# A reordered transformer block: loads in pieces, finer units in the convolution stage, new unit orders on four engines

## The chip, the cores and the metric

The kernel runs on the eight cores of one Trainium2 chip. Each core takes one sequence of the batch (512 rows of 128 values) and runs the whole network on it; the cores exchange nothing. The metric is device time in microseconds (us) of the slowest core. A core has five engines that run their own instruction streams and meet at semaphores: TensorE (PE in the profile; its weight loads are PEld), VectorE (DVE), ScalarE (ACT), GpSimd (POOL) and SyncE (SP), which here only issues DMAs.

## The reference

All in float32, `x` is 8 x 512 x 128:

```python
x = x + hyena(_layernorm(x))       # gated long convolutions, order 2
x = x + local_attention_ffn(_layernorm(x))   # 2 layers, 8 heads, window 64, then a gated FFN of width 341
x = x + attention(_layernorm(x))   # one head, scores masked by a product with tril
x = x + experts(_layernorm(x))     # 8 experts of width 256, top 2 by softmax gate

# hyena:
p = (einsum('bld,de->ble', x, proj_w) + proj_b).reshape(B, L, 3, D)
v = p[:, :, 0, :]
for stage in range(2):
    vf = rfft(v, n=512, axis=1)
    ff = rfft(filter_time[stage], n=512, axis=1)
    v = irfft(vf * ff, n=512, axis=1) * p[:, :, stage + 1, :]
```

## The kernel before, in words

**Units and orders.** The work of a core is cut into units, such as `hyT` (transpose), `spec` (spectrum of a filter) or `qkv` (one projection of one 128-row tile). Each of four engines has a written order of units in `PROGRAM`; on TensorE each unit also names the PSUM bank or banks that it writes (`cvB.01`). An engine runs its units strictly in that order and waits inside a unit for the semaphores of its inputs. The keys of a unit come in a fixed sequence (`KEYS_OF`): the first `qkv` is layer 0, tile 0, keys; then queries, then values. Below, `qkv032` means layer 0, tile 3, values (0 is queries, 1 keys, 2 values), `kr020` is layer 0, tile 2, queries. A unit that takes a bank waits until the bank's last reader has finished.

**Convolution stage (`hy*`, `spec`, `cv*`).** The rows are normalised (`lnA`, `lnB`), transposed (`hyT`), summed and subtracted with their mirror (`bf` on VectorE) and projected (`hyV` gives the value, `hyG` the gates of both stages, in two halves). A bias is added by a matmul with one row (`ones` or `fours` times `proj_b`) ahead of the projection. The transform of a filter is `spec` (eight matmuls for a stage), the forward transform of the data `cvA`, the product with the spectrum VectorE's `cvB`, the inverse transform TensorE's `cvB`, its assembly and the product with the gates `cvC`, and the input of the second stage `cvI`. After the second stage `hyO` turns two tiles round, and `xadd` adds the result to `x`: for each pair of tiles one addition of two SBUF operands (`x<-x,arena` in the profile, L1014) and one with a PSUM operand (`x<-ps,x`).

**Weights.** Everything is loaded into SBUF by a few DMAs, which SyncE issues at the start in the order of the packs: permute, filters, dft, rope, attn0, ffn0, attn1, ffn1, l1, experts. ScalarE issues half of `x`, then mix (`proj_w`) and row (`proj_b`). Weight matrices are multiplied as a high and a low part: `split` on ScalarE rounds a piece of 512 columns (`w_hi`), and `split` on GpSimd subtracts (`w_lo`, L1360). GpSimd's order begins `lnA lnA split split split rope0 split split split lnA lnA`: three pieces of attn0's `wqkv0`, two multiplications for the rotary tables (L1349), two pieces of ffn0, one of attn1, and only then the power of -0.5 for the second normalisation (`lnA`, L1365).

**Fillers.** A `warm` unit is two matmuls on a zero tile (L521, 256 columns); there are 72.

**Attention and later.** For each tile and n: `qkv`, squares (`sq`), their sums (`ssq`), the rotation (`rope` on VectorE), an addition (`rsum`) and a scaling (`kr`) on GpSimd, transposes (`qkt`), then scores (`sim`), maxima (`mx`), exponentials (`ex`), transposes (`pt`), `av`, division (`nrm`), `ot`, `wo`. `sh`, `fl`, `fT`, `w1`, `w2` are the FFN; `zT`, `l1p`, `sc`, `av1` the last attention; `gate`, `gT`, `gb`, `exA`, `exB` the experts.

Of the kernel before, what the change touches and what calls it, by code (L numbers as in the profile page):

```python
# [81 lines left out]
def packs_of(i):  # L82
# [3 lines left out]
    rolled = lambda v: np.concatenate([v[DH // 2:], v[:DH // 2]])  # L86
    packs = {
# [41 lines left out]
def joined(pack):  # L129
# [9 lines left out]
WARM, WARM_EACH = 72, 2  # L139
# [3 lines left out]
    "warm": [(n,) for n in range(WARM)], "hyT": [()], "bf": [()], "hyV": [()], "sd": [()], "hyG": [(0,), (1,)], "spec": [(0,), (1,)],  # L143
# [14 lines left out]
        warm.0 warm.1 warm.2 warm.3 warm.4 warm.5 warm.6 warm.7 warm.0 warm.1 warm.2 hyT.34 warm.5 warm.6 warm.7 warm.0  # L158
        hyV.12 spec.3 cvA.5 hyG.6 cvB.01 hyG.2 warm.3 warm.5 spec.0 warm.7 cvA.3 warm.5 cvB.40 warm.5 warm.3 warm.1
        warm.4 warm.5 warm.3 warm.1 warm.4 warm.5 hyO.3 warm.0 warm.7 warm.1 warm.4 warm.5 warm.2 warm.6 warm.0 warm.7  # L160
        warm.1 warm.4 warm.5 xT.2 warm.6 qkv.3 qkv.0 xT.7 qkv.1 qkv.4 qkv.5 qkv.6 qkv.2 qkv.3 qkv.1 qkt.7 warm.6 qkv.0
        qkt.6 sim.74 qkv.5 qkv.6 qkt.1 qkt.2 pt.7 pt.3 sim.14 av.27 qkt.0 qkt.3 warm.2 pt.1 sim.20 pt.3 warm.5 warm.4
        ot.7 av.51 qkt.4 wo.3 qkt.7 ot.5 sim.21 wo.4 pt.3 sh.6 pt.7 warm.5 pt.0 warm.4 warm.2 warm.5 pt.1 av.43 fT.2
        av.57 ot.0 w1.1 w1.6 w1.4 ot.3 wo.2 wo.5 sh.0 w2.7 warm.1 xT.6 warm.3 warm.2 warm.5 warm.4 fT.1 qkv.7 qkv.3
        w1.2 w1.5 w1.0 qkv.4 qkv.6 w2.1 qkv.7 xT.2 qkt.5 qkv.0 qkv.3 qkv.1 qkt.6 qkv.4 qkt.2 qkv.0 sim.75 qkt.3 qkv.6
        sim.12 qkv.3 qkt.7 qkt.0 pt.5 pt.1 sim.76 pt.0 pt.2 av.51 av.02 ot.5 warm.1 pt.7 ot.0 wo.1 qkt.2 wo.5 qkt.0
        sh.1 sim.34 pt.2 warm.5 warm.0 av.67 fT.5 pt.0 pt.2 ot.3 w1.1 w1.6 w1.4 av.75 warm.0 w2.2 ot.1 wo.6 wo.3 warm.4
        warm.0 warm.7 zT.5 sh.2 l1p.16 sc.40 warm.3 fT.7 warm.5 warm.1 warm.6 warm.3 warm.2 warm.5 warm.1 warm.6 warm.3
        warm.2 w1.0 w1.4 w1.5 zT.1 w2.6 exA.3 exA.2 exA.7 exA.0 gate.4 zT.5 exB.1 l1p.63 exA.2 sc.70 exB.5 gT.4 exA.6
        gb.2 exB.4 exA.2 exB.3 exB.0 exA.7 exB.1 exB.6 zT.2 exB.5 gate.4 exA.3 exA.7 exA.0 exB.2 exA.1 exA.6 exA.5 gT.4  # L170
        exB.3 exA.7 gb.0 exB.1 exB.6 exA.4 exB.5 exB.0 exB.2 exB.3
    """,
    "scalar": """
        hyT sd spec cvB split masks split split spec split split cvB split split split split split split xT sq sq xT rn
        vc sq vc sq rn rn qkt sq rn qkt sq vc rn sq ex ex qkt qkt pt pt rn sq ex qkt qkt ex rn pt pt rn ot ex qkt vc
        qkt ot split ex ex ex pt pt pt pt split fT split ot w1 w1 ot w1 xT fT sq sq w1 w1 w1 rn sq rn sq xT vc vc rn
        qkt sq sq rn qkt qkt rn rn sq qkt ex sq ex ex qkt qkt ex pt pt pt pt ex rn ot rn ot vc vc qkt split qkt ex pt
        pt ex ex fT pt w1 pt w1 w1 ot ot zT l1p sc fT w1 w1 w1 zT exA exA exA exA zT l1p gate exA gT sc exA exA exA zT
        exA exA exA gate exA exA gT exA exA exA
    """,  # L180
    "vector": """
        lnA lnA lnB lnB bf sd cvB cvC cvI cvB cvC xadd lnA xadd lnB lnA xT lnB ssq rope xT ssq rope ssq rope ssq rope
        ssq rope mx mx rope ssq rope mx ssq nrm mx rope ssq nrm mx mx nrm nrm wo mx wo mx sh fl nrm nrm fT nrm nrm w1
# [4 lines left out]
    """,
    "gpsimd": """
        lnA lnA split split split rope0 split split split lnA lnA rsum kr rsum kr rsum rsum kr kr rsum rsum kr kr split  # L190
        rsum rsum kr kr split split split split split sh split split fl sh fl rsum kr rsum rsum kr kr rsum kr rsum rsum
# [1233 lines left out]
```

## Time and profile before

| what | value |
|---|---|
| time, median of 3 runs | 175.68 us (175.47 to 176.16) |
| time of the profiled execution | 175.53 us |
| spans of its cores | 171.9 to 172.9 us |
| time around the span (175.53 - 172.9) | 2.6 us |
| TensorE busy | 160.7 us, 93% |
| VectorE, ScalarE, GpSimd busy | 120.7, 111.5, 69.5 us |
| matmuls | 1532, of which 144 are fillers |

A page of the profile sums one core; other views take any core. The page printed here is that of a core with a span of 172.7 us, and the views are those of core 0 (172.9 us) where they name no other. "Busy" counts a matmul until its modelled end, so that overlapping matmuls make TensorE look fuller than it is; the column PEld tells how its weight loads follow each other. An idle time is put down to the semaphore that came last.

### The profile page before, as it was taken

The page shows a single profiled execution, that of the slowest core. Times are in us where ns is not written, and L with a number is a line of the kernel's source. Part 1 is how long each engine was busy: PE and PEld are TensorE (multiplying, and loading weights), DVE is VectorE, ACT ScalarE, POOL GpSimd, SP SyncE. Part 2 cuts the span into 40 slices and gives each one's busy share as a digit, 9 for nine tenths or more (in the row PEclk, how much of TensorE's full clock was granted, in tenths as well). Part 3 has the DMA queues.
Part 4 walks back from the last instruction along what each step waited for, and adds up shares of the span by engine and source line. Part 5 has one row for each costly group of instructions (what it writes and reads, how often), then busy time and mean ns, then how long its engine had stood idle before and what let it go on. Part 6 is the DMA issues. An engine that isn't in the chain of part 4 may idle for free.

```text
span 172.7 us, 4332 instructions; the slowest of 8 cores (171.9 to 172.9 us)
## 1 busy us (share of the span) xinstructions
PE 160.7 (93%) x1532; PEld 141.3 (82%) x1532; DVE 120.7 (70%) x408; ACT 111.5 (65%) x291; POOL 69.5 (40%) x76
## 2 busy tenths in 40 slices
PE   6999988798899999989989999999998899999993
PEld 6988888576668989978947779878977798999992
DVE  4623939789989647557999966465586747988273
ACT  2120266178999999906899999896248377725630
POOL 0300199318998993831399944240131010010000
PEclk9999999999999999999999999999999999999999
DMA  6899999305020010000014000400000000001000
GB/s 137 216 301 316 313 337 325 147 0 123 21 46 0 4 31 4 4 4 0 0 25 104 0 0 4 96 0 4 2 0 0 6 0 0 0 4 32 0 0 30
DMA packets 3814, 11.38 MB, mean 66 GB/s; under 512 B 465, under 2 KB 1746, under 8 KB 3410
## 3 DMA queue, kind: packets, MB, share of 16 engines
q1 hardware_dynamic: 3376, 10.79, 21.8%
q10 hardware_dynamic: 418, 0.33, 0.8%
q8 instruction: 12, 0.20, 0.5%
q14 instruction: 8, 0.07, 0.1%
HBM read 8.99 MB, written 0.26 MB: 54 GB/s over the span
## 4 chain that ended last, share of the span: by engine, by line
PE 59%; DVE 13%; DMA 10%; ACT 9%; issue 3%; POOL 2%; SPq 1%; DVEq 0%; ACTq 0%
DMA pack_attn<-in_attn 10%; PE ps L792 9%; PE ps L687 4%; PE ps L672 4%; PE ps L648 4%; PE ps L501 4%; PE ps L498 4%; PE ps L658 4%; PE ps L499 4%; PE ps L626 3%; PE ps L724 3%; ACT spectra L913 3%; PE ps L633 2%; PE ps L494 2%; PE ps L680 2%
## 5 line engine op out<-in xcount | busy, mean ns | idle before, releaser
L521 PE MATMUL ps<-still 128*128 128x256 f32 x144 | 24.7, 316 | 1.5 <-DVE qT L1007 1.5
L521 PEld LDWEIGHTS ps<-still 128*128 128x128 f32 x144 | 20.7, 212 | 1.6 <-DVE qT L1007 1.5
L1365 POOL TENSOR_TENSOR rs<-rs,neg_half 128x2 f32<-128x2 f32 x8 | 5.5, 694 | 35.2 <-DVE rs L1014 35.1
L991 ACT ACTIVATE pack_experts<-ps,pack_experts 128x256 f32<-128x256 f32 x32 | 12.6, 475 | 8.9 <-PE ps L501 6.7
L913 ACT ACTIVATE spectra<-ps,peak 128x128 f32<-128x128 f32 x64 | 18.2, 399 | 0.2
L792 PE MATMUL ps<-pack_experts 128*128 128x128 f32 x128 | 16.1, 276 | 0.0
L792 PEld LDWEIGHTS ps<-pack_experts 128*128 128x128 f32 x128 | 15.2, 192 | 0.7 <-issue 0.5
L1403 POOL TENSOR_TENSOR t<-t,ss 128x512 f32<-128x512 f32 x12 | 12.4, 1040 | 5.9 <-ACT ss L878 5.7
L1360 POOL TENSOR_TENSOR wqkv_lo<-pack_attn,wqkv_hi 128x512 fp32r<-128x512 f32 x6 | 7.6, 1275 | 15.1 <-ACT wqkv_hi L826 15.1
L1180 DVE TENSOR_REDUCE peak<-ps 128x4 f32<-128x512 f32 x16 | 10.6, 683 | 4.0 <-PE ps L648 4.0
L1146 DVE TENSOR_REDUCE ss<-sq 128x8 f32<-128x512 f32 x16 | 10.7, 677 | 0.7 <-ACT sq L863 0.6
L491 PE MATMUL ps<-wqkv_hi,hT_hi 128*128 128x512 f32 x24 | 10.5, 437 | 0.6 <-ACT hT_hi L850 0.6
L1332 DVE SCALAR_TENSOR_TENSOR x<-ps,lg,x 128x128 f32<-128x128 f32 x32 | 9.7, 345 | 1.9 <-PE ps L792 1.2
L813 ACT ACT_TABLE_LOAD x7 | 9.0, 1283 | 2.5 <-issue 2.4
L863 ACT ACTIVATE sq<-ps 128x512 f32<-128x512 f32 x16 | 9.5, 598 | 1.7 <-PE ps L494 1.5
L494 PE MATMUL ps<-wqkv_hi,hT_lo 128*128 128x512 f32 x24 | 9.8, 409 | 0.4 <-DVE hT_lo L1014 0.3
L1397 POOL TENSOR_TENSOR t<-t 128x512 f32<-128x512 f32 x8 | 10.2, 1280 | 0.0
L658 PE MATMUL ps<-pack_permute,spectra 128*128 128x128 f32 x64 | 9.7, 277 | 0.3 <-ACT spectra L913 0.2
L498 PE MATMUL ps<-zT_hi,e_w_hi 128*128 128x256 f32 x32 | 9.7, 304 | 0.0
L648 PEld LDWEIGHTS ps<-arena,qT 64*64 64x64 f32 x256 | 6.9, 133 | 3.2 <-ACT qT L901 2.5
L492 PE MATMUL ps<-wqkv_lo,hT_hi 128*128 128x512 f32 x24 | 9.5, 395 | 0.0
L923 ACT COPY pT<-ps 128x512 f32<-128x512 f32 x16 | 9.0, 635 | 0.6 <-PE ps L658 0.6
(216 smaller groups left out, 472.1 us busy)
## 6 DMA issues: line engine op xcount, KB each, us to landing
pack_experts<-in_experts SPq DMA_DIRECT2D x1, 2120.0 KB, 26.8
vskew<-arena SPq DMA_DIRECT2D x14, 130.0 KB, 2.3
pack_attn<-in_attn SPq DMA_DIRECT2D x1, 1280.0 KB, 17.2
pack_ffn<-in_ffn SPq DMA_DIRECT2D x2, 601.0 KB, 19.4
pack_attn<-in_attn SPq DMA_DIRECT2D x1, 1152.0 KB, 19.8
pack_filters<-in_filters SPq DMA_DIRECT2D x1, 768.0 KB, 7.6
pack_dft<-in_dft SPq DMA_DIRECT2D x1, 704.0 KB, 9.8
pack_rope<-in_rope SPq DMA_DIRECT2D x1, 640.0 KB, 12.0
```

Of the source, the lines that this page charges most:

```text
L491: mm(o, acts[0], weights[0], start=True, stop=False)
L494: return mm(o, acts[1], weights[0], start=False, stop=True)
L498: mm(o, weights[0], acts[0], start=True, stop=False)
L521: last = mm(o[:, 0:CP], still[:, 0:P], still[:, 0:CP], start=True, stop=True)
L648: last = mm(o[par][q, j * FRAME:j * FRAME + n_keys], qT[ring(stage, key)][d, j, q], keys, start=False, stop=j == HEADS // 2 - 1)
L658: last = tr(o[:, j * P:(j + 1) * P], src[:, par, j, :], ident)
L792: last = mm(o[:, n * D:(n + 1) * D], eh[ring("exA", key, 4)][:, c, n * P:(n + 1) * P], w["e_w2"][:, e, c, :], start=c == 0, stop=c == EH / ...
L913: last = activation(pr[g][:, par, j, :], o[:, j * FRAME:(j + 1) * FRAME], ACT.Exp, bias=peak[:, g, par, j:j + 1])
L991: activation(eh[ring("exA", key, 4)][:, c, :], bank(stage, key, "h")[:, c * CP:(c + 1) * CP], ACT.Relu, bias=w["e_b1"][:, e, c:c + 1]).the ...
L1146: v.reduce_sum(ss[:, g4, 0, of_heads], sq[:, of_heads, :], AX).then_inc(sem["ss"], 1)
L1180: v.tensor_reduce(peak[:, g, par, :], bank("sim", (l, t), par).rearrange("p (j k) -> p j k", k=FRAME), AX, ALU.max, negate=True).then_inc( ...
L1403: g_.tensor_tensor(t1[g4][:, n, :, :], t1[g4][:, n, :, :], ss[:, g4, 2, of_heads].unsqueeze(2).to_broadcast([P, HEADS, DH]), ALU.mult).the ...
```

## The change

The first loads are cut. Filters come in two pieces: the taps of stage 0 with the whole transform matrix `filt`, and the taps of stage 1. `proj_w` leaves ScalarE's queue and comes as two loads on SyncE's, the columns of the value (`mixV`) and those of the gates (`mixG`). The dft pack comes as `fwd` (4 x 128 columns) and the rest. The order on SyncE's queue is now `x`, permute, filters, mixV, mixG, fwd, dft, taps1, rope, attn0 and so on. Each user waits for its piece alone.

The bias products become a unit `hyB` with three keys (the value, and each half of the gates). `spec` becomes four units of half a stage. Both `hyG` stand behind the first inverse transform, and their bias products stand ahead of it. All orders and bank numbers are new; the fillers are 71.

```diff
-        "filters": {"taps": i["L0_attn_filter_time"].reshape(...), "filt": c["filt"]},
+        "filters": {"taps0": taps[:, 0], "filt": c["filt"], "taps1": taps[:, 1]},
...
-BESIDE = ("mix", "row")
+FILT0 = TAPS * D // P + 4 * TAPS
+LOADS = {
+    "permute": ("permute", 0, 2 * P),
+    "filters": ("filters", 0, FILT0),
+    "mixV": ("mix", 0, D),
+    "mixG": ("mix", D, 3 * D),
+    "fwd": ("dft", 0, 4 * P),
+    "dft": ("dft", 4 * P, 11 * P),
+    "taps1": ("filters", FILT0, FILT0 + TAPS * D // P),
+}
+WHOLE = ("rope", "attn0", "ffn0", "attn1", "ffn1", "l1", "experts")
...
-            for name in packs:
-                if name not in BESIDE:
-                    sp.dma_start(pack_sb[name], pack_dram[name]).then_inc(loaded[name], 16)
+            for name, (pack, c0, c1) in LOADS.items():
+                sp.dma_start(pack_sb[pack][:, c0:c1], pack_dram[pack][:, c0:c1]).then_inc(loaded[name], 16)
+            for name in WHOLE:
+                sp.dma_start(pack_sb[name], pack_dram[name]).then_inc(loaded[name], 16)
...
+                elif stage == "hyB":
+
+                    need("row")
+                    if key[0] == 0:
+                        pe.wait_ge(setup_row, 1)
+                    if key[0]:
+                        o = take(stage, key, "G")
+                        for n in range(2):
+                            mm(o[:, n * ORDER * D:(n + 1) * ORDER * D], ones, w["proj_b"][:, D:], start=n == 0, stop=False)
+                    else:
+                        mm(take(stage, key, "sums")[:, 0:D], fours, w["proj_b"][:, 0:D], start=True, stop=False)
...
                 elif stage == "spec":
 
-                    need("filters")
+                    i, half = key
+                    need("taps1" if i else "filters")
                     o = take(stage, key, "S")
-                    for n in range(4):
+                    for n in range(2):
...
                 elif stage == "cvA":
-                    need("dft")
+                    need("fwd")
```

The heads of the orders before and after, with the keys written out and a run of n fillers as `warm n`:

```
TensorE before
warm11 hyT warm4 hyV spec0 cvA0 hyG0 cvB0 hyG1 warm2 spec1 warm1 cvA1 warm1 cvB1 warm9 hyO warm12 xT00 warm1
qkv001 qkv000 xT01 qkv002 qkv011 qkv010 qkv012 qkv021 qkv020 qkv022 qkt001 warm1 qkv031 qkt000 sim00 qkv030
qkv032 qkt011 qkt010 pt000 pt001 sim01 av00 qkt021 qkt020 warm1 pt010 sim02 pt011 warm2 ot00 av01 qkt031
wo00 qkt030 ot01 sim03 wo01 pt020 sh00 pt021 warm1 pt030 warm3 pt031 av02 ... w200 warm1 xT10 warm4 fT01
TensorE after
warm8 hyB0 warm3 hyT hyB1 spec00 hyV spec01 cvA0 hyB2 cvB0 hyG0 hyG1 spec10 spec11 warm3 cvA1 warm3 cvB1
warm11 hyO warm8 xT00 warm5 qkv001 xT01 qkv000 qkv002 warm2 qkv011 warm1 qkv010 qkv012 qkt001 qkv021 qkv020
qkv022 qkt000 qkv031 sim00 qkv030 warm1 qkt011 qkt010 pt000 pt001 sim01 qkv032 av00 qkt021 qkt020 pt010
pt011 sim02 ot00 av01 qkt031 wo00 qkt030 ot01 sim03 wo01 pt020 sh00 pt021 pt030 pt031 warm2 av02 ... w200
warm3 xT10 warm2 fT01
ScalarE before
... cvB0 split split ... xT00 sq001 sq000 xT01 rn001 vc00 sq011 vc01 sq010 rn000 ... (experts' split 0 behind ot01)
ScalarE after
... cvB0 split split spec spec split ... xT00 sq001 split(experts 0) xT01 sq000 vc00 rn001 rn000 sq011 ...
VectorE before
... cvC1 xadd0 lnA10 xadd1 lnB10 lnA11 xT00 lnB11 ssq001 rope001 xT01 ssq000 rope000 ssq011 rope011 ssq010
rope010 ssq021 rope021 mx000 mx001 rope020 ssq020 rope031 mx010 ...
VectorE after
... cvC1 xadd0 lnA10 xadd1 lnB10 lnA11 xT00 lnB11 rope001 ssq001 ssq000 rope000 xT01 ssq011 ssq010 rope011
rope010 ssq021 ssq020 mx000 mx001 rope021 rope020 rope031 mx010 ...
GpSimd, before and after alike
lnA lnA split split split rope0 split split split lnA10 lnA11 rsum001 kr001 ...
```

Behind these heads the same units stand in slightly other places. Among them, GpSimd's `split` of attn1's second piece moves behind the keys and queries of layer 0, and in the last part `gate`, `sc` and single `exA` and `exB` units change places with their neighbours. Behind `xT10` (with its `warm` units) TensorE's order has 22 fillers before and 21 after.

## Rows read from the trace of the kernel before

**Rows 1.** The page (span, engines), and two lines of the view of cores.

```profile
span 172.7 us, 4332 instructions; the slowest of 8 cores (171.9 to 172.9 us)
...
PE 160.7 (93%) x1532; PEld 141.3 (82%) x1532; DVE 120.7 (70%) x408; ACT 111.5 (65%) x291; POOL 69.5 (40%) x76
...
core 1: 172.7 us, clock 1.000
core 2: 172.9 us, clock 0.998
```

**Rows 2.** Windows, core 0: stretch, length, busy PE, PEld, DVE, ACT, POOL, clock, DMA.

```profile
36.00:50.00 14.00, 12.54 (x93) 9.54 (x92) 13.54 (x29) 12.93 (x39) 10.84 (x10) 1.00 0.26 59
50.00:76.00 26.00, 25.62 (x367) 22.59 (x366) 16.53 (x50) 23.16 (x62) 20.10 (x20) 1.00 0.03 8
...
142.00:173.00 31.00, 28.02 (x229) 26.48 (x227) 20.87 (x94) 14.43 (x37) 0.69 (x1) 1.00 0.03 9
```

**Rows 3.** The chain of waits, core 0: start, length, what.

```profile
12.96 1.16 PE ps L581 x8
14.12 1.06 PE ps L557 x4
15.18 1.06 PE ps L560 x4
...
20.83 1.78 PE ps L569 x16
...
47.48 2.19 ACT spectra L913 x8
```

**Rows 4.** DMA issues of core 0: size, and us from issue to landing.

```profile
pack_experts<-in_experts SPq DMA_DIRECT2D x1, 2120.0 KB, 27.5
...
pack_filters<-in_filters SPq DMA_DIRECT2D x1, 768.0 KB, 9.0
```

**Rows 5.** Windows of core 0 in the loading phase (columns as in rows 2).

```profile
2.00:3.00 1.00, 1.00 (x7) 1.00 (x6) 0.09 (x1) 0.65 (x1) 0.00 (x0) 1.00 0.72 207
...
4.00:5.00 1.00, 1.00 (x6) 1.00 (x6) 0.92 (x8) 0.00 (x0) 0.06 (x1) 1.00 0.57 144
...
8.00:9.00 1.00, 1.00 (x8) 0.77 (x7) 0.97 (x4) 0.37 (x1) 0.00 (x0) 1.00 0.88 260
...
21.00:25.00 4.00, 3.45 (x31) 3.25 (x30) 2.71 (x9) 1.67 (x5) 4.00 (x5) 1.00 0.99 331
```

**Rows 6.** Timeline: GpSimd and VectorE of core 1, and VectorE of core 3.

```profile
21.04 3.75 POOL L1360 TENSOR_TENSOR wqkv_lo<-pack_attn,wqkv_hi 128x512 fp32r<-128x512 f32 x3 [15.07 <-ACT wqkv_hi L826]
...
28.77 1.27 POOL L1360 TENSOR_TENSOR wqkv_lo<-pack_attn,wqkv_hi 128x512 fp32r<-128x512 f32 x1
...
28.58 1.61 DVE L1014 TENSOR_TENSOR x<-x,arena 128x128 f32<-128x128 f32 x1
...
28.95 0.63 DVE L1014 TENSOR_TENSOR x<-x,arena 128x128 f32<-128x128 f32 x1
```

**Rows 7.** Timeline: VectorE of core 0; transpose L610 of cores 0, 1, 2.

```profile
29.49 0.29 DVE L1014 TENSOR_TENSOR x<-x,arena 128x128 f32<-128x128 f32 x1
...
33.02 0.44 PE L610 MATMUL ps<-pack_permute,y 128*128 128x128 f32 x2
...
32.86 0.44 PE L610 MATMUL ps<-pack_permute,y 128*128 128x128 f32 x2 [0.69 <-DVE y L1042]
...
33.06 0.44 PE L610 MATMUL ps<-pack_permute,y 128*128 128x128 f32 x2
```

**Rows 8.** Timeline of core 0: 24 fillers; a projection unit and the next.

```profile
29.95 2.94 PEld L521 LDWEIGHTS ps<-still 128*128 128x128 f32 x24
...
38.55 0.39 PE L491 MATMUL ps<-wqkv_hi,hT_hi 128*128 128x512 f32 x1
...
39.25 0.39 PE L491 MATMUL ps<-wqkv_hi,hT_hi 128*128 128x512 f32 x1
```

**Rows 9.** Timeline of core 0: GpSimd's additions for tile 2.

```profile
48.31 2.53 POOL L1397 TENSOR_TENSOR t<-t,pack_dft 128x512 f32<-128x512 f32 x2
```

More of the change, by code:

```diff
@@ L142 @@
     "lnA": NORMS, "lnB": NORMS,
-    "warm": [(n,) for n in range(WARM)], "hyT": [()], "bf": [()], "hyV": [()], "sd": [()], "hyG": [(0,), (1,)], "spec": [(0,), (1,)],
+    "warm": [(n,) for n in range(WARM)], "hyT": [()], "bf": [()], "hyB": [(0,), (1,), (2,)], "hyV": [()], "sd": [()], "hyG": [(0,), (1,)],
+    "spec": [(i, half) for i in range(ORDER) for half in range(2)],
     "cvA": [(0,), (1,)], "cvB": [(0,), (1,)], "cvC": [(0,), (1,)], "cvI": [(1,)], "rope0": [()], "hyO": [()], "xadd": EACH_PAIR,
@@ L157 @@
     "tensor": """
[L158 to L171, printed above, removed]
+        warm.0 warm.1 warm.2 warm.3 warm.4 warm.5 warm.6 warm.7 hyB.0 warm.1 warm.2 warm.3 hyT.45 hyB.6 spec.7 hyV.1
@@ L176 @@
[L176 to L179, printed above, removed]
+        hyT sd spec spec cvB split split spec spec split split masks split cvB split split split split split split xT
@@ L250 @@
     "warm": [("F", "warm_ps", 1)],
-    "hyV": [("sums", "sd_sums", 1), ("diffs", "sd_diffs", 1)],
-    "hyG": [("G", "cv_out", 1)],
-    "spec": [("S", "spec_sb", 2)],
+    "hyV": [("diffs", "sd_diffs", 1)],
+    "hyG": [],
+    "spec": [("S", "spec_sb", 1)],
     "cvA": [("X", "cv_m2", 1)],
@@ L282, in banks_of @@
         return [("inner", "cvZ_sb", 1), ("outer", "cv_in", 1)]
+    if stage == "hyB":
+        return [("G", "cv_out", 1)] if key[0] else [("sums", "sd_sums", 1)]
     if stage == "qkv":
@@ L304, in free_key @@
         return key[:2]
-    return {("hyG", "cv_out"): (ORDER - 1,), ("hyO", "x1"): (PAIRS - 1,), ("cvB", "cv_in"): (1,)}.get((stage, event), key)
+    return {("hyB", "cv_out"): (ORDER - 1,), ("hyB", "sd_sums"): (), ("hyO", "x1"): (PAIRS - 1,), ("cvB", "cv_in"): (1,)}.get((stage, event), key)
 PLAN = plan_banks(program_of("tensor"), banks_in("tensor"))
@@ L550, in _ @@
                     half = key[0]
-                    need("mix")
-                    need("row")
-                    pe.wait_ge(setup_row, 1)
                     pe.wait_ge(sem["hyT_sb"], n_of("hyT_sb", (), half + 1))
-                    o = take(stage, key, "G")
-                    for n in range(2):
-                        mm(o[:, n * ORDER * D:(n + 1) * ORDER * D], ones, w["proj_b"][:, D:], start=n == 0, stop=False)
+                    need("mixG")
+                    o = bank("hyB", (half + 1,), "G")
                     for n in range(2):
@@ L585, in _ @@
                     pe.wait_ge(sem["cv_m1"], n_of("cv_m1", key))
+                    need("dft")
                     z = {q: take(stage, key, tag)[:, n * D:(n + 1) * D]
@@ L832, in _ @@
                 elif stage == "spec":
+                    i, half = key
                     act.wait_ge(sem["spec_ps"], n_of("spec_ps", key))
-                    for n in range(2):
-                        copy(spec_s[:, key[0], n, :], bank(stage, key, "S")[:, n * 2 * D:(n + 1) * 2 * D]).then_inc(sem["spec_sb"], 1)
+                    copy(spec_s[:, i, half, :], bank(stage, key, "S")[:, 0:2 * D]).then_inc(sem["spec_sb"], 1)
                 elif stage == "cvB":
```

70 lines of the change are left out of this document (40 added, 30 removed).

## The prediction

> **What bounds the kernel now.** I read the cores first, then the chain of waits, then windows by stage, and last the timelines of single cores around the point where the first stage hands over. The slowest core sets the time; core 2 spans 172.9 us and core 1 172.7 [rows 1]. The granted clock is 1.00 in every window shown [rows 2], so the clock plays no part in the sum. TensorE is busy for 93% of the span [rows 1], and from 50 to 76 us for 25.62 of 26 us [rows 2]: there it is the bound, with ScalarE close behind (23.16). From 36 to 50 us the bound is VectorE, 13.54 of 14 us [rows 2]. At the end, from 142 to 173 us, TensorE is busy for 28.02 of 31 us [rows 2].
>
> The front is another matter. The chain runs over a load, the forward transform at 12.96 us, then over the gates' bias products and the gates (1.06 us each) that stand between it and the inverse transform, and at 20.83 us over a filter spectrum [rows 3]. These are the things that the change moves.
>
> But a second chain runs beside it, and the chain view of core 0 doesn't show it. On core 1 GpSimd begins the splits at 21.04 us, when attn0 has landed and ScalarE has cast the first piece, and works without a gap until 28.77 + 1.27 = 30.04 us [rows 6]. The first addition of `xadd` there, two operands in SBUF, 128 x 128, begins at 28.58 us and takes 1.61 us; on core 3 it takes 0.63 us, on core 0, where GpSimd had finished, 0.29 [rows 6, 7]. On core 1 it ends 0.15 us behind GpSimd's run, and it did not get in at 28.77, where one GpSimd instruction ended and the next began [rows 6]. So `xadd` waits for GpSimd's whole run if it comes before the run's end. The transpose `xT00` (L610) of core 1 is then at 32.86 us, 2.82 us behind the end of the run, hardly before those of core 0 (33.02) and core 2 (33.06) [rows 7]. This run begins with the landing of attn0, and its units are alike before and after the change.
>
> **The change part by part: the front on TensorE.** Filters landed 9.0 us after their issue [rows 4], that is at 10.7. In their place 0.64 MB must land instead of 0.77, and mix (0.19 MB), which ran beside them, comes behind them: 0.32 MB less, at 0.26 MB per us [rows 5] some 1.2 us, so 9.4 to 9.5. Then come two half spectra (half of 1.78 us each [rows 3], 0.9) and `hyV` (eight records, as the transform's 1.16 [rows 3], 0.9 when it follows other work): the transform starts at 12.2 instead of 12.96, if `fwd` has landed; it ends 0.46 + 0.13 MB before the old dft pack did, so it has. Before, 15.18 + 1.06 = 16.24 us was the end of the gates, and only then the inverse transform began [rows 3]. After, it needs the product of VectorE, about 1.2 us behind the transform's start plus 0.7, or the bias `hyB2` of 1.06 [rows 3] behind the transform's 1.16, whichever is later: 12.2 + 2.2 = 14.4 at the most. That is 1.8 us sooner. The gates then stand behind the inverse transform and take their two times 1.06 us there, beside the assembly `cvC`; the second spectrum, 1.78 us, follows them instead of standing between `cvC` and `cvA1`, with three filler units more. I take 1.9 us for `hyO` and `xadd`, bounds 0.7 (only the bias products leave the path) and 2.3. SyncE issues four DMAs more, each some 0.45 us; the largest load's data comes much later than its issue, so I take nothing for them. TensorE now waits for the row of the bias behind eight fillers, and `hyT` is queued behind that wait; a delay of up to half a microsecond there ends ahead of the filters' landing.
>
> **The handover.** `xadd` would be ready at 29.49 - 1.9 = 27.6 us on core 0 and at 26.7 on core 1. On core 1 GpSimd runs until 30.04. So there nothing is gained, and `xT00` stays at 32.86; on core 0 and core 2 the old 33.0 falls to their own runs' ends. The slowest core therefore gains 33.06 - 32.86 = 0.2 us, if the weights land as before. They won't quite: value columns, gate columns and taps1 (0.33 MB) now come in rows of 512 or 1024 bytes on the queue ahead of attn0. In the window in which `x` comes in 512-byte rows the engines moved 207 GB/s, later 331 [rows 5]; 0.33 MB takes 1.6 or 1.0 us, so 0.6 later; half of it I take, 0.3, as mix and filters were not in long rows only. Bounds are nothing, and at 144 GB/s [rows 5] 1.3 us. The term is -0.2 + 0.3 = +0.1 us (-1.4 to +1.1). In the Trainium skill the page DMA: Bandwidth & Descriptors, in its part on measured bandwidth, holds transfers under 64 KB to be dominated by descriptors, with 138 GB/s at 64 KB; by that rate of another path, 0.33 MB would take 2.4 us, an estimate on its side of 1.4 us late.
>
> **36 to 50 us.** Rotation of the first keys now precedes their sums, ScalarE casts a piece of the experts between the squares of keys and queries (it needs the experts, landed 27.5 us after an issue at 6.7 [rows 4], 34.2 us; the squares end a little later), and the first maxima come ahead of the rotation of `020` and `021`. Before, `ex000` begins at 47.48 us, 14.46 behind `xT00` on core 0 [rows 3, 7]. Counting VectorE's units after by their own lengths I come to the same start, with one rotation more pending. I take 0; the cast costs 0.6 if ScalarE has no slack.
>
> **50 to 76 us.** Behind `pt001` TensorE has 7 filler units up to `w200`, after it 2. A filler matmul costs 2.94 / 24 = 0.12 us, a unit 0.245 [rows 8]: -1.2 us. `qkv032` comes behind `pt001` instead of ahead of it, and one such unit is 39.25 - 38.55 = 0.70 us [rows 8]. Sum -0.5 us. ScalarE, the next busiest (23.16 of 26 [rows 2]), loses a cast here too, so it doesn't hold TensorE back. Bounds: -1.2, and 0 if ScalarE's chain is the real one.
>
> **Behind.** 21 filler units instead of 22 stand behind `xT10`, and the rest are swaps of neighbours. `w1002` ahead of `wo02`, `sc` ahead of `fl`, `gate` ahead of an `exA`: each has cover in TensorE's queue, which is nearly full (28.02 of 31 us [rows 2]). I take 0, bounds -0.6 and +0.6, some two units either way.
>
> **Sum.** +0.1 - 0.5 = -0.4 us on the profiled execution's 175.53 us gives 175.1 us. The median is 0.15 us above that execution, so 175.2 us, 0.3% faster.
>
> **The rivals.**
>
> *The lock opens between instructions.* If `xadd` got in at the first end of a GpSimd instruction, the 1.9 us would carry to `xT00`: 175.68 - 1.9 - 0.5 = 173.3 us. Against it stands core 1, whose addition passed such an end [rows 6]. For it, or for half of it, speaks that the landing of attn0 differs by core, and a run of the program in which the latest core gets it 1 us sooner gives 174.2 by the same sum. In the Trainium skill SBUF, State Buffer, in its part on who interferes with whom, says that a VectorE instruction with two SBUF inputs and a GpSimd instruction that reads SBUF share a port, which the first to start holds for its whole instruction while the other fully blocks. By that rule the wait would end with one GpSimd instruction, at most 1.3 us; this trace agrees on the block and shows 1.61 us. Chance of the whole case 0.18.
>
> *The middle gains more.* `xT00` as forecast, but the new orders close more of the gaps from 50 us on: 175.68 + 0.1 - 1.2 - 0.3 = 174.3 us. Nothing in the rows speaks for more than the fillers. Chance 0.10.
>
> *The rotations come too late (the other side).* `020` and `021` are rotated behind the first maxima. Before, GpSimd starts the additions for them at 48.31 us [rows 9], 15.3 behind `xT00`. After, VectorE has sums and maxima of tile 0 until 15.0 and then 1.4 us for each rotation: the additions begin at 16.5, 1.2 us later, and `qkt020` with them. If TensorE and ScalarE can't fill this from `qkv032` and earlier `pt` units, the stretch from 50 to 76 us loses 1.2 instead of winning 0.5: 175.68 + 0.1 + 1.2 = 177.0 us. It decides from a delay of 0.8 us on. Against it: `qkv032`, 0.70 us, now stands just ahead of `av00` and `qkt020`. Chance 0.13.
>
> *The small loads push the weights.* attn0 lands 1.3 us later, GpSimd's run ends 1.3 later on every core, and `xT00` is at 34.2: 175.68 + 1.1 - 0.5 = 176.3 us. The low rates of rows 5 speak for it, the small share of small rows against it. Chance 0.11.
>
> **How the numbers follow.** The forecast has a chance of 0.48, with a range of its own of 174.6 to 176.0. A measurement of this kernel tells a difference from 0.5% on, 0.9 us, so faster is under 174.8 and slower over 176.6 us. Faster: 0.18 + 0.10 + 0.06 of the forecast = 0.34. Slower: 0.13 + 0.03 of the loads' case + 0.01 = 0.17. The rest, 0.49, is the same. The range that leaves out no more than 2 in 10 goes from 173.5 (most of the first rival) to 176.8 (all of the last rival, the lower part of the third).
>
> **What the profile of the changed kernel would show.** `cvA0` at about 12.2 us and the inverse transform 2 us behind it; `hyG` behind it. On most cores an `x<-x,arena` addition of over 1 us that ends 0.15 us behind GpSimd's last `wqkv_lo`, and L610 some 2.8 us behind that end: this is the step that carries the forecast. If the addition takes 0.29 us at 27.6 us, the first rival holds. `ex000` 14.5 us behind L610; `w200` 0.5 us nearer to it than before. The forecast would be wrong if attn0's landing moved by more than half a microsecond, or if GpSimd's run had a gap into which the addition fits.

## The result, and the profile after

The changed kernel is 0.8% slower. Its undisturbed executions took 176.40, 176.87 and 177.31 us, those of the kernel before 175.09 to 176.16; the ratio is 1.0083, 95% interval 1.0045 to 1.0121. The forecast was 175.2 us, 0.3% faster, with a range of 173.5 to 176.8; the median lies just outside it. (Executions in which a whole die ran at a lower clock, and a few that took over 1.5% more than the fastest of their kernel, are left out here and below.)

The page, which sums a late core, has 1.2 us more span and 2.7 us more of busy TensorE than before [rows 1], for two matmuls less:

```profile
span 173.9 us, 4331 instructions; the slowest of 8 cores (170.7 to 173.9 us)
...
PE 163.4 (94%) x1530; PEld 143.3 (82%) x1530; DVE 120.3 (69%) x408; ACT 111.2 (64%) x291; POOL 69.8 (40%) x76
```

More busy time for fewer instructions points to slower ones. The first load is not late: on core 0 the filters land 7.5 us after their issue at 1.73 us instead of 9.0 [rows 4]:

```profile
pack_experts<-in_experts SPq DMA_DIRECT2D x1, 2120.0 KB, 24.5
...
pack_filters<-in_filters SPq DMA_DIRECT2D x1, 640.0 KB, 7.5
```

The view of cores of the profiled execution shows where to look. Before, the eight spans lay within one microsecond [rows 1]. After:

```profile
core 0: 171.1 us, clock 1.000
core 1: 173.0 us, clock 0.990
core 2: 173.9 us, clock 1.000
core 3: 173.5 us, clock 1.000
core 4: 170.7 us, clock 1.000
core 5: 173.9 us, clock 1.000
core 6: 173.9 us, clock 1.000
core 7: 173.7 us, clock 1.000
```

Two cores have gained 1.8 and 1.6 us, six have lost 0.3 to 2.0. The other two executions show the same two groups (170.2 to 171.6, and 173.2 to 174.9) on other cores. Each core seems to draw, and the metric takes the worst of eight. An average over cores would show hardly anything.

The timeline of TensorE on an early core (0) and a late one (6), first 16 us. Columns: start, length, instruction; L535 is a filler matmul, L559 and L557 are bias products with one row (`1*128`), L587 a half spectrum, L599 the forward transform.

```profile
1.46 3.78 PE L535 MATMUL ps<-still 128*128 128x256 f32 x16 [1.46 <-DVE qT L1025]
5.73 0.98 PE L535 MATMUL ps<-still 128*128 128x256 f32 x6
7.85 1.13 PE L557 MATMUL ps<-qT 1*128 1x256 f32 x4
9.24 1.16 PE L587 MATMUL ps<-pack_filters 128*128 128x128 f32 x8 [0.27 <-DMA pack_filters<-in_filters]
...
12.03 1.06 PE L599 MATMUL ps<-arena,pack_dft 128*128 128x128 f32 x8
```

```profile
1.46 3.78 PE L535 MATMUL ps<-still 128*128 128x256 f32 x16 [1.46 <-DVE qT L1025]
5.17 0.79 PE L559 MATMUL ps<-qT 1*128 1x128 f32 x2
5.89 1.65 PE L535 MATMUL ps<-still 128*128 128x256 f32 x6
8.75 2.07 PE L557 MATMUL ps<-qT 1*128 1x256 f32 x4
10.75 2.08 PE L587 MATMUL ps<-pack_filters 128*128 128x128 f32 x8
```

The same instructions take twice as long on core 6: four bias products 2.07 us against 1.13, a half spectrum 2.08 against 1.16. That is TensorE's lower level (1.2 GHz) against the higher (2.4). The first 16 fillers run slow on both cores, 3.78 us. On core 0 the next six are fast; on core 6 the clock does not rise before about 14 us, although TensorE never pauses. The column of the granted clock reads 1.00 there all the same. One window of core 6, inside that half spectrum (columns as in [rows 2]):

```profile
11.00:12.00 1.00, 1.00 (x6) 1.00 (x7) 0.00 (x0) 0.00 (x0) 0.00 (x0) 1.00 1.07 383
```

So the lengths tell the level at the start, and the column shows a fall only once the clock has risen. Core 1 has such a fall, 0.50 from 12 to 14 us, behind its bias products and a wait for the filters.

What the late cores lose at the front stays to the end. The first transpose (L629, before L610 [rows 7]) and the rest behind it:

```profile
31.35 0.44 PE L629 MATMUL ps<-pack_permute,y 128*128 128x128 f32 x2 [1.32 <-DVE y L1060]
```

```profile
34.20 0.44 PE L629 MATMUL ps<-pack_permute,y 128*128 128x128 f32 x2 [0.89 <-DVE y L1060]
```

Core 0 (first) ends at 171.1, core 6 at 173.9: both 139.7 us behind the transpose. Before it was 139.8 to 139.9 on all eight.

On the early cores the block of `xadd` is there. GpSimd and VectorE of core 0:

```profile
27.24 1.29 POOL L1378 TENSOR_TENSOR wqkv_lo<-pack_attn,wqkv_hi 128x512 fp32r<-128x512 f32 x1
```

```profile
27.40 1.28 DVE L1032 TENSOR_TENSOR x<-x,arena 128x128 f32<-128x128 f32 x1
```

The addition is ready at 27.40, 2.1 us sooner than before [rows 7], ends at 28.68, 0.15 behind GpSimd's 28.53, and the transpose starts 2.82 us behind 28.53.

### The profile page after: what moved, and what is told of

Its sections match the earlier page's. It is cut to its first block, busy times and chain, and to the rows that moved or that the text cites. A ratio compares the mean times of both kernels' runs of the same rounds, so it can differ in the third digit from the quotient of the medians.

```text
span 173.9 us, 4331 instructions; the slowest of 8 cores (170.7 to 173.9 us)
## 1 busy us (share of the span) xinstructions
PE 163.4 (94%) x1530; PEld 143.3 (82%) x1530; DVE 120.3 (69%) x408; ACT 111.2 (64%) x291; POOL 69.8 (40%) x76
## 4 chain that ended last, share of the span: by engine, by line
PE 69%; DVE 14%; ACT 6%; issue 4%; DMA 2%; POOL 2%; ACTq 0%; DVEq 0%
PE ps L811 8%; PE ps L706 4%; PE ps L691 4%; PE ps L667 4%; PE ps L645 4%; PE ps L512 3%; PE ps L515 3%; PE ps L677 3%; PE ps L513 3%; PE ps L535 3%; PE ps L587 3%; PE ps L508 3%; PE ps L743 2%; DMA qT<-in_row 2%; PE ps L699 2%
## 5 line engine op out<-in xcount | busy, mean ns | idle before, releaser
L535 PE MATMUL ps<-still 128*128 128x256 f32 x142 | 24.1, 315 | 1.5 <-DVE qT L1025 1.5
L535 PEld LDWEIGHTS ps<-still 128*128 128x128 f32 x142 | 20.7, 211 | 2.2 <-DVE qT L1025 1.5
L691 PEld LDWEIGHTS ps<-vskew,pT 128*64 128x64 f32 x128 | 8.0, 138 | 2.4 <-ACT pT L941 1.9
L691 PE MATMUL ps<-vskew,pT 128*64 128x65 f32 x128 | 9.0, 224 | 0.8 <-ACT pT L941 0.8
```

The source lines that it names most:

```text
L535: last = mm(o[:, 0:CP], still[:, 0:P], still[:, 0:CP], start=True, stop=True)
L691: last = mm(o[q, j * (DH + 1):(j + 1) * (DH + 1)], weights[:, par, j, q], values[:, t, 2 * j + par, :], start=True, stop=True)
```

## The experiments

The changed kernel was timed in one group and the experiments in five more, each against the kernel before on the same chip; a ratio is estimated over all undisturbed executions of both and need not be that of the two medians. "Cores late" is the share of all cores of the undisturbed executions with a span over 173.2 us.

| kernel | undisturbed median, us | before, us | ratio (95%) | cores late |
|---|---|---|---|---|
| changed | 176.87 | 175.18 | 1.0083 (1.0045 to 1.0121) | 54% |
| e1 | 176.02 | 175.10 | 1.0047 (1.0017 to 1.0078) | 28% |
| e2 | 175.91 | 175.10 | 1.0034 (1.0001 to 1.0066) | 24% |
| e3 | 177.10 | 175.10 | 1.0110 (1.0073 to 1.0146) | 42% |
| e4 | 176.19 | 175.10 | 1.0062 (1.0033 to 1.0091) | 39% |
| e5 | 176.36 | 175.24 | 1.0045 (1.0002 to 1.0089) | 42% |
| e6 | 176.90 | 175.24 | 1.0058 (1.0023 to 1.0094) | 36% |
| e7 | 177.01 | 175.24 | 1.0093 (1.0048 to 1.0138) | 77% |
| e8 | 177.20 | 175.24 | 1.0101 (1.0058 to 1.0143) | 28% |
| e9 | 175.46 | 175.15 | 1.0022 (0.9971 to 1.0072) | 23% |
| e10 | 174.38 | 175.15 | 0.9956 (0.9929 to 0.9982) | 0% |
| e11 | 174.63 | 175.15 | 0.9956 (0.9927 to 0.9986) | 2% |
| e12 | 175.51 | 175.15 | 1.0010 (0.9976 to 1.0044) | 10% |
| e13 | 174.05 | 175.20 | 0.9924 (0.9875 to 0.9974) | 0% |
| e14 | 174.90 | 175.20 | 0.9968 (0.9929 to 1.0008) | 0% |
| e16 | 173.74 | 175.30 | 0.9905 (0.9865 to 0.9945) | 0% |

The kernel before has 3 to 4% late cores in each of the five groups of experiments. A core on which the clock falls, but whose span stays under 173.2 us, does not count as late.

**e1, the bias product behind the fillers.**

```diff
-warm.5 warm.6 warm.7 hyB.0 warm.1 warm.2 warm.3 hyT.45 hyB.6 spec.7
+warm.5 warm.6 warm.7 warm.1 warm.2 warm.3 hyB.0 hyT.45 hyB.6 spec.7
```

> The changed kernel with one unit moved: the value's bias product hyB0 stands behind all eleven filler units of the start instead of behind eight. Theory C (clock): in the changed kernel fillers and transforms of the first 14 us run at half rate on the late cores (six fillers take 1.65 us there and 0.98 on core 0), because one-row products stand where fillers stood before the clock had risen; with eleven units in a row the clock is up on every core before hyT, as in the kernel before. Then all cores look like the early ones of the changed kernel: L629 at 31.1 to 31.6 us, spans 170.7 to 171.6, time about 174.0 us, ratio to before 0.992. Rival S (splits): the late cores are late because the third split of attn0 waits for ScalarE behind the copies of the second spectrum (GpSimd idle for 1.46 us there) or because small loads push attn0; moving a bias product changes nothing, the spans keep two groups, 170.7 to 171.6 and 173 to 175, time 176.4 to 177.3, ratio 1.008. If hyB1, also one-row products, holds the clock down by itself, some cores stay late.

Some of it came: the ratio fell from 1.0083 to 1.0047 (the intervals overlap) and the late share from 54% to 28%. In the profiled execution the clock is up by 7.1 us on all eight cores, and then falls again on five. Core 0, TensorE and windows (columns as in [rows 2]):

```profile
7.88 1.19 PE L557 MATMUL ps<-qT 1*128 1x256 f32 x4
9.12 2.08 PE L587 MATMUL ps<-pack_filters 128*128 128x128 f32 x8
```

```profile
7.00:8.00 1.00, 0.65 (x4) 0.48 (x5) 0.31 (x3) 0.37 (x1) 0.00 (x0) 1.00 0.94 252
8.00:9.00 1.00, 1.00 (x4) 0.54 (x4) 0.97 (x3) 0.23 (x1) 0.00 (x0) 0.91 1.13 343
9.00:10.00 1.00, 0.95 (x5) 0.88 (x5) 0.54 (x2) 0.15 (x1) 0.00 (x0) 0.50 0.93 303
```

Here TensorE waits for hardly anything between the bias products, which end at 9.07, and the half spectrum at 9.12, and the clock falls just before 9 us. It had waited 0.38 us ahead of them, inside `hyT`, so this core alone does not part rows from waits. Rival S, which let the late cores be late by their splits or loads, had forecast no change of the late share, and the lengths on the late cores speak against it; e10 below closes it.

**e3 and e8, the kernel before without and with one-row fillers.**

```diff
-warm.5 warm.6 warm.7 warm.0 warm.1 warm.2 hyT.34
+warm.5 warm.6 warm.7 hyT.34
```

> The kernel before with eight filler units at the start instead of eleven, nothing else. Theory C in the form that the time filled ahead of hyT matters: on cores where the clock has not risen when the fillers end (at about 5.2 us), TensorE is idle until hyT at 6.3 us and the transposes and the next fillers run at half rate; cvA0 then comes up to 3 us later on those cores, spans fall in two groups, 172 to 173 and 174 to 175, time 176 to 177.5, ratio 1.00 to 1.01. In the form that only the one-row products matter: nothing changes, 175.3, ratio 1.000.

```diff
+deep = 1 if 8 <= key[0] <= 10 else P
-    last = mm(o[:, 0:CP], still[:, 0:P], still[:, 0:CP], start=True, stop=True)
+    last = mm(o[:, 0:CP], still[0:deep, 0:P], still[0:deep, 0:CP], start=True, stop=True)
```

> The kernel before with its filler units 8, 9 and 10 (six matmuls just ahead of hyT) made from one row of zeros instead of 128: same number, same columns, same time, nothing else changed. Theory R: on the cores whose clock has not risen by then it rises late, as with eight fillers in e3: spans in two groups, 172 to 173 and 174 to 175, time 176.5 to 177.3, ratio 1.010. If only whether TensorE is busy matters: as before, 175.1, ratio 1.000.

Both make the old kernel 1.0 to 1.1% slower. In e3 idle time takes the fillers' place, in e8 work on one row. On cores 1 and 2 of e8 the 22 matmuls of the start take 5.36 us, and eight full fillers from 7.94 us on still take 1.95 and 2.00 us (1.2 at the higher clock): the rise is late there. On cores 6 and 7, the slowest two, the clock had risen and falls between 8 and 9 us. Core 6 of e8:

```profile
8.07 1.78 PE L522 MATMUL ps<-still 128*128 128x256 f32 x8
...
10.50 2.08 PE L547 MATMUL ps<-pack_mix,arena 128*128 128x128 f32 x8
```

```profile
8.00:9.00 1.00, 1.00 (x8) 1.00 (x8) 0.65 (x2) 0.00 (x0) 0.00 (x0) 0.70 0.78 273
9.00:10.00 1.00, 1.00 (x5) 0.78 (x5) 0.86 (x3) 0.38 (x1) 0.00 (x0) 0.50 1.06 304
```

So the fillers of the start matter for the time, although nothing waits for their results; and work on one row does not stand in for them.

**e5 and e6, the bias rows away from the wait.** In e5 `hyB1` goes behind `cvA0` and four fillers take its place; e6 has eight fillers there.

```diff
-hyT.45 hyB.6 spec.7 hyV.1 spec.2 cvA.3 hyB.4 cvB.01
+hyT.45 warm warm warm warm spec.7 hyV.1 spec.2 cvA.3 hyB.6 hyB.4 cvB.01
```

> The kernel of e1 with hyB1, four one-row products of 1.1 us, moved behind cvA0 (next to hyB2), and four filler units, 1.0 us, in its place ahead of the first half spectrum; the wait for the filters stays as it is. In e1 the clock had risen on all cores, and on five of eight it fell again to 0.50 at about 10 us, behind hyB1 and a wait of 0.6 to 1.6 us for the filters. Theory R (one-row products): the clock fell because one-row products stood ahead of the wait; with full fillers there, as in the kernel before, which waited up to 1.46 us without a fall, it stays up. Then cvA0 is at 12.0 to 13.4 us by the landing of the filters, L629 at 31.1 to 32.0, spans 170.7 to 171.9, time 174.0 to 174.3 us, ratio 0.994. Rival W (waiting): the wait itself lets the clock fall, whatever ran ahead of it; then this kernel is as e1, 176.0 us, with cores at 172.5 to 174.

> The kernel of e5 with eight filler units (2.0 us) ahead of the first half spectrum instead of four, so that TensorE hardly waits for the filters. By theory R and by rival W alike no core's clock falls. The first half spectrum starts at 10.0 to 10.5 us on every core, cvA0 at about 12.9 to 13.4, L629 at about 31.9 to 32.3, spans 171.6 to 172.1, time 174.2 us. If e5 still has late cores and this one has none, W is right; if both have none, R is right and the four more units cost the early cores 0.9 us and the slowest nothing.

The time didn't come, and the traces still speak for R, the reading that one-row products let the clock fall, against rival W, that waiting does. No core's clock falls near the wait for the filters, where five of eight had in e1. Now they fall behind the place to which the bias rows went, where there are eight in a row, in e6 (without a wait) on three cores and in e5 on six. Core 2 of e5:

```profile
12.97 1.99 PE L557 MATMUL ps<-qT 1*128 1x256 f32 x8
14.89 1.98 PE L608 MATMUL ps<-arena,pack_dft 128*128 128x128 f32 x8
```

```profile
14.00:15.00 1.00, 1.00 (x6) 0.61 (x5) 0.43 (x2) 0.00 (x0) 0.00 (x0) 1.00 0.86 307
15.00:16.00 1.00, 1.00 (x5) 1.00 (x6) 0.00 (x0) 0.00 (x0) 0.00 (x0) 0.52 1.11 399
```

TensorE is busy for 1.00 in both windows. The fall moved with the rows.

**e9, bias rows between fillers.** Eleven fillers, then `hyT warm hyB0 warm hyB1 warm warm warm spec`.

> The changed kernel with its start re-ordered: eleven fillers, hyT, then hyB0 and hyB1 spread among five filler units (`warm hyB0 warm hyB1 warm warm warm`) up to the first half spectrum; the one-row products stay, all behind hyT, none next to the wait for the filters. Theory R (a stretch of one-row products lets the clock fall or not rise, although TensorE works): 0.5 us and 1.0 us of them with full fillers on both sides; the trace of e1 had falls after 1.1 us of them on five of eight cores, so falls become rarer and may not vanish. Without falls: first half spectrum at 10.5 us on all cores, L629 at 31.9 to 32.3, spans 171.6 to 172.1, time 174.2 us. With falls on one or two cores: 175 to 176 us. Rival W (waiting for the filters): no fall at all, as nothing waits, 174.2.

23% of the cores are late, four of eight in the profile. Nothing waits where these falls begin, between 9 and 11 us, so rival W cannot explain them. Full work on both sides of 1 us of one-row work does not protect.

**e10, the same products over 128 rows.** This is the experiment that settles it: no engine's order of units is touched.

```diff
-ones, fours = (qT[1][0:1, n * P:(n + 1) * P] for n in range(2))
+ones, fours = (qT[1][:, n * P:(n + 1) * P] for n in range(2))
+bias = qT[0][:, 0:3 * D]
...
-    mm(o[...], ones, w["proj_b"][:, D:], start=n == 0, stop=False)
+    mm(o[...], ones, bias[:, D:], start=n == 0, stop=False)
...
+act.wait_ge(bias_zero, 1)
+g_.memset(bias, 0.0).then_inc(bias_zero, 1)
```

(GpSimd sets the block to zero, and the load of the row waits for that.)

> The changed kernel, all orders as they are; only the bias products contract 128 rows instead of one (the row of the bias lies in a block whose other 127 rows GpSimd has set to zero). Same matmuls, columns and places, same result. Theory R: with this alone the clock rises on every core by 6 to 7 us and never falls; cvA0 at 12.0 to 13.4 by the landing of the filters, L629 at 31.1 to 32.2, spans 170.7 to 172.0, time 174.0 to 174.4 us, ratio 0.993 to 0.996. If the rows don't matter (the break or the wait does): as the changed kernel, 176.9 us.

No core is late, in any of eight executions; 174.38 us against 176.87, and 0.44% faster than the kernel before. Splits and loads are those of the changed kernel, so rival S is out. Core 6, which waits 1.14 us for the filters:

```profile
5.03 0.95 PE L537 MATMUL ps<-still 128*128 128x256 f32 x6
...
7.47 1.03 PE L559 MATMUL ps<-qT 128*128 128x256 f32 x4
...
9.63 1.16 PE L589 MATMUL ps<-pack_filters 128*128 128x128 f32 x8 [1.14 <-DMA pack_filters<-in_filters]
```

The full products take 1.03 us for four, no more than the one-row ones (1.13 at the higher clock), and 1.14 us of idle time behind them does no harm to the clock. The profiled execution shows no fall on any core. In the other seven, five cores have a mean clock of 0.99, with spans of 172.2 to 173.0 us, so a smaller loss is left; the traces of e11 and e14 below show where such a one lies.

**e11 and e12, the wait filled, and whole loads.** e11 is e10 with `hyB0` behind all eleven fillers and four fillers ahead of the half spectrum; e12 is e11 with the old loads.

> The kernel of e10 with hyB0 behind all eleven fillers and four filler units between hyB1 and the first half spectrum, so that TensorE never pauses for the filters. Theory R: as e10, no late cores; 0 to 0.2 us slower on the early cores, the same on the latest, 174.2 us. If e10 still has late cores and this one none, the wait is a second cause.

> The kernel of e11 with the loads of the kernel before (filters, dft and mix whole, mix on ScalarE's queue). It tells what the pieces are worth without the clock in it. Forecast of the step: filters 1.2 us sooner in pieces and the forward matrices with them, so here cvA0 is 0.8 to 1.2 us later than in e11 and the slowest core 0.3 to 1.0 us later: time 174.5 to 175.2. If the landing hardly depends on the pieces: within 0.2 us of e11.

e11 equals e10: the wait for the filters, behind the rise, is no second cause. Only its core 2 has a fall in the profiled execution, to 0.50 between 33 and 36 us, behind 1.83 us of idle time ahead of the transpose (span 172.8 us).

e12 is 0.9 us slower than e11, but this is not the price of whole filters. With mix ahead of it on ScalarE's queue the row of the bias lands late, and on seven of eight cores TensorE waits 0.54 to 1.19 us for it ahead of `hyB0`; for the filters only two cores wait, 0.16 and 0.47 us. Core 2:

```profile
7.07 0.80 PE L558 MATMUL ps<-qT 128*128 128x128 f32 x2 [0.54 <-DMA qT<-in_row]
...
8.94 1.91 PE L556 MATMUL ps<-qT 128*128 128x256 f32 x4
```

Four full bias products take 1.91 us instead of 1.03: on cores 2 and 5 the clock has not risen yet, and they are the slowest (173.3 and 173.2 us). So a wait ahead of the rise costs even with full rows. What the pieces are worth in time stays open; what is shown is the landing, 7.5 us behind the issue instead of 9.0 on core 0, where 1.2 us less was forecast. **e7** has the same late row (up to 2.79 us of waiting) and one-row products besides, and its 177.01 us can't be taken apart.

> The kernel of e5 with the loads of the kernel before: filters and dft whole, mix whole on ScalarE's queue ahead of the row. If the pieces are worth what the forecast took, 1.2 us for the filters and 0.5 for the forward matrices, the first half spectrum is 1.2 us later than in e5 and cvA0 0.8 to 1.2 us later, and the slowest core with it unless GpSimd's run sets the end: time 0.3 to 1.0 us above e5. If the landing is set by the queue's start and not by the size of the piece, it is within 0.3 us of e5.

**e2, e13, e16 and e15: GpSimd's run out of the way.** Orders behind the third split of attn0, `A` for the power of the second normalisation:

```diff
-rope0 split split split A A      (changed, e1, e10)
+rope0 split A split A split      (e2 on e1; e16 on e10)
+rope0 split A A split split      (e13 on e10)
+rope0 split split A A ... split  (e15 on e10)
```

> The kernel of e1 with GpSimd's order `split split split rope0 split lnA split lnA split` in place of `split split split rope0 split split split lnA lnA`: its first run without a gap ends one and a half pieces sooner, at about 27.0 instead of 28.5 us. The block theory: on the early cores of the changed kernel the addition x<-x,arena is ready at 27.4 us and takes 1.28 us, ending 0.15 us behind GpSimd's run (28.53); with the run over at 27.0 it takes 0.29 us, and the transpose L629 comes 1.0 us sooner than in e1, at 30.2 to 30.6 us; if nothing else is late the time is 1.0 us under that of e1, 173.0 us. Rival: the split pieces now stand in the second normalisation; they delay the power (lnA, 0.69 us) or block VectorE's next addition of two SBUF operands by up to 1.3 us, and L629 stays where it is in e1 or the next transpose comes later: time of e1 within 0.3 us.

> The kernel of e10 with GpSimd's order `split split split rope0 split lnA lnA split split` in place of `split split split rope0 split split split lnA lnA`: of its first run without a gap the last 1.8 us move behind the two powers. In e10 no core is late by its clock any more and the addition x<-x,arena is blocked on all eight cores until 0.15 us behind GpSimd's run, for 0.57 to 1.78 us instead of 0.29. If the block is what holds e10, the addition takes 0.29 to 0.4 us on every core, L631 is 3.5 us behind its start, 30.3 to 31.5 us, and the time 0.8 us under e10, 173.6 us. If the splits now slow the normalisation by as much (y<-x,mv,rs took 0.75 and 1.02 us in e2 instead of 0.60), it stays within 0.3 us of e10.

In e2 the addition takes 0.29 us on all eight cores, but the clock falls hide what that is worth. In e10 the addition takes 0.57 to 1.78 us, on all eight cores, and in e13 0.29 on all: `L631` is at 30.45 to 31.00 instead of 30.62 to 32.26. But the end is 140.1 to 140.5 us behind it instead of 139.7. The cost shows in VectorE's second pair of `y`, core 0 of e13 and of e10:

```profile
33.04 1.47 DVE L1063 TENSOR_SCALAR y<-x,mv,rs 128x128 f32<-128x128 f32 x2
```

```profile
33.05 0.60 DVE L1063 TENSOR_SCALAR y<-x,mv,rs 128x128 f32<-128x128 f32 x2
```

In e13 it stands beside a split of GpSimd, 32.90 to 34.18; it ends 0.87 us later, and that core's end is 0.7 us later relative to the transpose.

> The kernel of e10 with GpSimd's order of e2 (`split split split rope0 split lnA split lnA split`). e2 had L629 3.67 us behind the addition's start and the end 139.8 us behind L629: with additions at 27.0 to 27.6 us L631 is at 30.6 to 31.3, spans 170.4 to 171.1, time 173.4 us. e13, with both late pieces behind the second power, had 140.4 behind; if the 1.28 us piece there is what costs, e16 pays it too and ends as e13, 174.0.

> The kernel of e10 with one change in GpSimd's order: the first piece of attn1 (1.3 us) leaves the run ahead of the second normalisation and joins the five pieces behind the keys and queries of layer 0; nothing is put into the normalisation, where the pieces of e13 stretched two y<-x,mv,rs from 0.60 to 1.47 us and gave back what the addition had gained. The run ends at about 27.5 us instead of 28.8, the addition waits at most 0.6 us: L631 at 30.4 to 31.3 us on all cores, spans 170.2 to 171.2, 173.4 to 173.7 us. If the later place costs TensorE something (layer 0's second half waits for GpSimd), the end is more than 139.8 us behind L631 and the gain is gone.

e16 is the best version, 173.74 us, 0.95% faster than the kernel before by the ratio. On core 1 the addition takes 0.29 us, `y` 0.75 and 1.02 instead of 0.60, and the end is 139.7 behind `L631` on six of eight cores (140.6 on the worst). e15 had two undisturbed executions, 173.93 and 174.43 us, too few for a ratio; its addition still took up to 0.75 us.

**e4 and e14, the old orders behind `xT00`.**

> The kernel of e1 up to the first transpose xT00, and from there on all four engines' orders of the kernel before. It tells what the new orders behind xT00 are worth. The forecast put 0.5 us on the stretch from 50 to 76 us in their favour: then e4 takes 0.5 us more than e1. The traces of both kernels show the end 139.85 us (before) and 139.7 us (after) behind the transpose: then e4 is within 0.2 us of e1, and the whole of the change lies ahead of xT00.

> The kernel of e10 up to the first transpose xT00, and all engines' orders of the kernel before from there: what the new orders behind xT00 are worth, without the clock in it. The traces so far: the end is 139.7 us behind xT00 with the new orders and 139.85 with the old ones, so 0.15 us more than e10; the forecast's middle term says 0.5 us more.

e4's end is 139.84 to 139.96 us behind the transpose, e1's 139.63 to 139.70: 0.2 us for the new orders. e14 takes 0.5 us more than e10, less than the intervals can tell. In its profile the end is 139.8 to 140.7 behind the transpose, and part of that is the clock: on cores 1, 4, 6 and 7 it falls to 0.50 between 33 and 37 us (ends 140.1 to 140.7 behind), on the other four it does not (139.8 to 140.2). Core 1:

```profile
33.00:34.00 1.00, 1.00 (x3) 0.80 (x4) 0.47 (x2) 0.44 (x1) 0.00 (x0) 0.55 0.08 16
```

TensorE had been busy for 0.27 and 0.41 of the windows from 30 to 32 us. The old order has one filler unit behind `xT00` where the new one has five; whether that decides it was not tested. So the new orders behind `xT00` are worth some 0.2 us by e1 and e4, and the rest of e14's 0.5 us may be these falls.

## Why the prediction was wrong

**The step that failed** is in the first part, "so the clock plays no part in the sum", and with it the pricing of the moved bias products at 1.06 us and of the removed fillers at nothing. The column of the granted clock read 1.00 from 2 us on [rows 2, 5]; the lengths at the start did not agree with it. Cores 1 and 7 of the kernel before, 22 filler matmuls:

```profile
1.46 5.06 PE L521 MATMUL ps<-still 128*128 128x256 f32 x22 [1.46 <-DVE qT L1007]
```

```profile
1.46 4.21 PE L521 MATMUL ps<-still 128*128 128x256 f32 x22 [1.46 <-DVE qT L1007]
```

22 matmuls at 0.12 us [rows 8] would be 2.7 us. They ran slow up to the rise, and the rise came at different times: the 22 take 5.06 us on three cores and 4.21 to 4.92 on the others. The change then did two things there that the sum took as free: at the start it put one-row products behind the eighth filler unit (e1 took them out, the late share fell from 54 to 28%), and it replaced the four filler units ahead of `hyV` by `hyB1`, four one-row products (e10 takes out what both do, the share is 0). By the two ratios, 1.0083 and 0.9956, this is worth 1.3%, 2.2 us, where the sum had nothing. A late core pays 2.3 to 3.1 us at the transpose (33.4 to 34.2 against 31.1); the slowest of eight had it in all three executions.

**The front on TensorE: right on early cores.** `cvA0` at 12.03 us (forecast 12.2), the addition ready at 27.40 (27.6).

**The handover: mechanism right, two sizes off.** The addition ended 0.15 us behind GpSimd's run on both early cores, and the transpose started 2.82 us behind the run's end. The loads did not push the run on the whole, where the sum had 0.3 us later: it began at 20.55 us on core 1 instead of 21.04 [rows 6], and over the eight cores at 19.3 to 20.8 instead of 19.0 to 21.0 (19.0 to 20.4 in e10). The slowest core of e10 has its transpose at 32.26, 0.8 us sooner than before; the term said 0.1 later. And GpSimd's "whole run" was too strong. On the early cores the addition was ready after GpSimd's last instruction had begun (27.40 against 27.24 on core 0), so they can't tell the run from one instruction. In e14 core 0 got in where one GpSimd instruction ended and the next began (27.64), core 4 let such an end pass (28.41). GpSimd on core 0 and on core 4, then VectorE on each:

```profile
26.09 1.55 POOL L1382 TENSOR_TENSOR w_lo<-pack_ffn,w_hi 128x512 fp32r<-128x512 f32 x2
27.58 1.36 POOL L1382 TENSOR_TENSOR wqkv_lo<-pack_attn,wqkv_hi 128x512 fp32r<-128x512 f32 x1
```

```profile
26.84 1.57 POOL L1382 TENSOR_TENSOR w_lo<-pack_ffn,w_hi 128x512 fp32r<-128x512 f32 x2
28.33 1.33 POOL L1382 TENSOR_TENSOR wqkv_lo<-pack_attn,wqkv_hi 128x512 fp32r<-128x512 f32 x1
```

```profile
27.32 0.47 DVE L1035 TENSOR_TENSOR x<-x,arena 128x128 f32<-128x128 f32 x1
```

```profile
27.48 2.33 DVE L1035 TENSOR_TENSOR x<-x,arena 128x128 f32<-128x128 f32 x1
```

Six cores of e14 got in at an end, two did not. In e10 one did, four let an end pass, and on three the addition was ready only in GpSimd's last instruction. What decides it is open. The first rival was therefore partly right. The Trainium skill, page SBUF — State Buffer, section "Who interferes with whom", would end the wait with the one instruction that runs; six cores of e14 agree, the 2.33 us of core 4 does not.

**36 to 76 us: the sum about right, the place wrong, and given back.** On core 0 the first exponential is 13.82 us behind the transpose instead of 14.46: 0.64 us in the stretch that I priced at nothing. From there to `w200` it is only 0.04 more, where I had 0.5; that the total, 0.68, is near 0.5 is luck. `w200` of core 0, before and after:

```profile
75.94 1.56 PE L724 MATMUL ps<-pack_ffn,pack_attn 128*128 128x128 f32 x12
```

```profile
73.59 1.56 PE L743 MATMUL ps<-pack_ffn,pack_attn 128*128 128x128 f32 x12
```

That is 42.92 and 42.24 us behind the transpose. **Behind it** the term of nothing failed: of the 0.68 us, 0.1 is left at the end (139.88 and 139.75 behind). The rotations, the third rival, cost nothing that shows: `w200` is earlier.

With the clock of the start out, -0.8 us for the transpose of the slowest core and -0.1 behind it make -0.9 us; e10 measured -0.77. The forecast had -0.4, and got there with +0.1 for the transpose.

## What to carry to other kernels

Read the start of every core, not of one, and compare the lengths of equal instructions there: a clock column that reads 1.00 says nothing about a clock that hasn't risen yet. Ahead of and around a critical chain, price a matmul also by whether it keeps TensorE's clock up: products of one row are no fillers (e8, e10), and a wait ahead of the rise costs too (e3, e12). When a load changes its queue, look at what stood behind it there as well: e12 measured the row of the bias, not the filters. Where the metric is the slowest of several cores, a change that makes each core's time a draw costs the whole spread, even if half of the cores gain.

## What the runs showed that was not expected

One-row matmuls let the clock fall though TensorE was busy for 1.00 of the window (e5, core 2), while the same products over 128 rows, equally long, did not in the profiled execution of e10 (and no core of 64 was late). Four of them with hardly a wait behind were enough on core 0 of e1, with two more 1.9 us earlier and a wait of 0.38 us between. Full-depth work does not keep the clock up by itself either: behind 1.83 us of idle time it fell at 33 us on core 2 of e11. The block between GpSimd and VectorE was seen also with an instruction with one SBUF tile and two small scalars as inputs: two `y<-x,mv,rs` took 1.47 us beside a split instead of 0.60.
